# Two fused transformer layers on one core: the opening rebuilt, and five small moves in the order of the work

## The chip, the cores and the metric

The kernel runs on one core of one Trainium2 chip. The metric is the device time of one execution in microseconds (us), as the median of several runs. The five engines are PE (TensorE, matmuls), DVE (VectorE), ACT (ScalarE), POOL (GpSimd) and SP (SyncE, which here only issues DMAs and waits).

## What is computed

The input `x` is 8 sequences of 256 tokens with 256 features, so 2048 tokens in float32.

```python
# layer 0
xn = layernorm(x)
q, k, v = split(xn @ Wqkv.T + b)              # 16 query heads of 16, one key/value head
attn = softmax(mask(q @ k.T / 4)) @ v         # causal
hid = silu(qlinear(xn, wq_gate)) * qlinear(xn, wq_up)   # 704 wide, W = (int - 128) * scale
x = x + attn @ out_w.T + out_b + qlinear(hid, wq_down)
# layer 1
xn = layernorm(x)
q, k, v = (xn @ (codes * scales) + b for each)          # 16 heads of 128, 4-bit codes, scales per 32
x = x + softmax(q @ k.T / sqrt(128)) @ v @ (wo_codes * wo_scales) + bo \
      + sum over the 2 best of 16 experts of w_e * expert_e(xn) + shared(xn)
# an expert and the shared network: (silu(t @ w1.T) * (t @ w3.T)) @ w2.T
```

Products are taken in the float32r format with each operand split in a "high" part (rounded) and a "low" part (the rest): high·high + high·low + low·high. So most tiles are produced twice, the high part on ACT and the low part on DVE or POOL.

## The kernel before

**Opening (L143 to L280).** A staging block, closed by a barrier of all engines, loads the raw weights and makes the working weights: SP issues the loads (L206 to L219, with `x` last, L211), POOL 17 small loads of columns (L226) and the memsets, ACT the high parts, DVE the conversions of the quantized weights (L264, L266, L272) and the low parts (L278). `raw_int` is one buffer that holds the gate, the up and then the shared weights in turn. Only after the block do the statistics and the normalisation of the first tokens run (L668 to L681).

**Layer 0 (`stage_layer0`)** works through 4 turns of 512 tokens, each of 24 steps. A step is one unit of attention: scores on PE (L897, L899), the row maximum on DVE (L792), exponentials on ACT (L553), transposes on PE (L907), their high and low parts on ACT (L561) and DVE (L796), and the product with the values (L923 to L925). Beside them tables place further items at steps: `FFN_AT` the feed-forward tiles, `OUT_AT` the output projections (L974 on), `XN1_AT` and `NORM_AT` the second normalisation, `BACK_AT` the shared network, sums and router logits of the turn before (L847, L868, all in the one bank `ps_b`). The items of the next turn (transposed tokens `xT`, queries `q`, keys and values `kv`) are placed at steps 16, 18, 19 and 21. The queries go through memory to change their layout: `store_q` (L437) writes them to `d_q_scr`, `load_q` (L445) reads them back into `q3`, three DMAs for each half.

SP's queue holds all of it in one order. Beside the queries it carries `chunk(n)`, 16 a turn: it stores the finished split weights of layer 1 (L424) and loads codes and scales of the chunk after next (L412, L413), which POOL splits (L514, L516, L518). POOL also makes `rstd` (L507) and the low part of the hidden tiles (L522). `chunk_of` gives the step of each chunk: in the last turn chunk n at step n.

**Layer 1 (`stage_second`)** runs 64 heads (16 for each of four token blocks). The end of layer 0's last turn, its shared network among it, is handed out over heads 0 to 2. From head 16 the experts run beside the heads: the routed tokens lie in tiles of 128 slots, and each tile passes the phases X (transposes, L1692), U, H and D (up and gate, transposes, down), at six slots a head, 48 tiles in 32 heads. In an even head slot 4 holds an X. ACT and DVE take its result as `xTe` (L1361, L1453) and, just before, the attention output as `oT` (L1420, L1446).

## Time and profile before

| | us |
|---|---|
| runs shown: median (lowest to highest of 3) | 1205.67 (1202.24 to 1207.03) |
| the profiled execution, its own time | 1202.86 |
| its span | 1201.1 |
| PE busy in it | 1080.2 (90%) |
| DVE, ACT, POOL busy | 836.8, 686.4, 497.0 |
| granted TensorE clock, mean | 0.981 |

By stage, PE's busy time stands so: nothing in the first 39.2 us; 58.42 of 70.0 in the rest of turn 0 from 61 to 131; 89.14 of 97.8 in turn 1, 86.93 of 94.3 in turn 2, 91.56 of 107.8 in turn 3 with its flush; 39.63 of 51.3 from 430.9 to 482.2 (heads 0 to 2); then 129.76 of 133.8, 413.40 of 423.0 (the expert stage) and 152.72 of 162.0.

How to read it: busy time says where an engine works, not what bounds. PE is the busiest engine, and where it waits, the row of the wait names the instruction that ended it. The profiled execution is 2.81 us below the median of the runs.

### The profile page before, as it was taken

Reading aid. Unit: us, or ns where it says so; the run is one execution under the profiler, and the core shown is the slowest. Engines: PE = TensorE matmul, PEld = TensorE weight load, DVE = VectorE, ACT = ScalarE, POOL = GpSimd, SP = SyncE. Lnnn points to the kernel's source line nnn. Section 1 sums busy time; section 2 is a strip of 40 time slices with the busy share of each in tenths; the row PEclk is TensorE's granted clock in tenths of the full one; section 3 lists DMA queues with packets and bytes.
Section 4 is the critical chain, followed back from the end, with each engine's and each line's share of the span. In section 5 each row is a group of like instructions: output and inputs, shape, how many; then the busy total and the mean of one; then the engine's idle time right before and its main releaser. Section 6 shows DMA issues by size and latency. Waiting matters only on the chain.

```text
span 1201.1 us, 21567 instructions
## 1 busy us (share of the span) xinstructions
PE 1080.2 (90%) x7522; PEld 990.8 (82%) x7522; DVE 836.8 (70%) x1613; ACT 686.4 (57%) x1918; POOL 497.0 (41%) x566
## 2 busy tenths in 40 slices
PE   0688899999889887999999999999999999999997
PEld 0477777888878776888889999998999999999996
DVE  3557578687676555788777767776767776777775
ACT  1266566466556443555566666666666666565553
POOL 6246455345456300000783434344434344388500
PEclk9989899999989999999999999999999999999999
DMA  6565863764765506653453445444444543233230
GB/s 159 113 142 156 162 189 99 182 169 152 173 157 186 180 18 204 175 194 128 144 168 119 147 135 161 144 134 125 144 138 130 167 144 113 95 112 102 75 106 19
DMA packets 148558, 166.89 MB, mean 139 GB/s; under 512 B 14082, under 2 KB 114723, under 8 KB 148387
## 3 DMA queue, kind: packets, MB, share of 16 engines
q1 hardware_dynamic: 144834, 157.10, 45.3%
q0 software_dynamic: 3616, 8.40, 2.2%
q8 instruction: 62, 1.02, 0.4%
q14 instruction: 46, 0.37, 0.1%
HBM read 116.70 MB, written 48.76 MB: 138 GB/s over the span
## 4 chain that ended last, share of the span: by engine, by line
PE 57%; DVE 19%; ACT 7%; POOL 4%; issue 4%; DMA 3%; SPq 2%; DVEq 0%; POOLq 0%; ACTq 0%
PE ps_m L1647 21%; PE ps_s L1647 9%; PE ps_t L1647 4%; PE ps_b L1647 3%; POOL d_xs L1300 3%; DVE probs_a L1623 3%; PE ps_c L1647 3%; ACT probs L553 2%; PE ps_b L847 2%; PE ps_t L1763 2%; PE ps_c L1763 2%; DMA scales<-d_scales 2%; PE ps_t L907 2%; DVE neg_max L792 2%; ACT probs_a L1412 2%
## 5 line engine op out<-in xcount | busy, mean ns | idle before, releaser
L1647 PE MATMUL ps_m<-xTa,w_qk 128*128 128x512 f32 x768 | 199.2, 399 | 3.8 <-DVE v L1468 1.6
L1412 ACT ACTIVATE probs_a<-ps_s,neg_max_a 128x256 f32<-128x256 f32 x256 | 118.0, 473 | 145.1 <-DVE neg_max_a L1615 145.1
L1647 PEld LDWEIGHTS ps_m<-xTa,w_qk 128*128 128x128 f32 x768 | 137.7, 189 | 33.6 <-issue 4.9
L553 ACT ACTIVATE probs<-ps_s,neg_max 128x128 f32<-128x128 f32 (+1 forms) x256 | 104.8, 421 | 58.8 <-DVE neg_max L792 57.5
L1313 POOL CAST we_down<-raw_down_e 88x512 fp32r<-88x512 f32 x48 | 29.3, 610 | 231.0 <-DMA raw_down_e<-in_we_down 231.0
L1615 DVE TENSOR_REDUCE neg_max_a<-ps_s 128x2 f32<-128x512 f32 x128 | 88.1, 691 | 51.7 <-PE ps_s L1647 50.0
L1647 PE MATMUL ps_m<-w_v,xTa 128*128 128x256 f32 x768 | 106.1, 288 | 0.0
L561 ACT ACTIVATE pT<-ps_t 128x512 fp32r<-128x512 f32 x96 | 57.6, 600 | 83.8 <-PE ps_t L907 83.0
L1647 PE MATMUL ps_t<-pTa,v 128*128 128x256 f32 x768 | 103.5, 284 | 0.0
L1647 PE MATMUL ps_s<-kTa,qTa 128*128 128x256 f32 x768 | 102.9, 283 | 0.3 <-DVE kTa L1446 0.2
L1647 PEld LDWEIGHTS ps_s<-kTa,qTa 128*128 128x128 f32 x768 | 96.7, 191 | 1.0 <-DVE kTa L1446 0.9
L1647 PEld LDWEIGHTS ps_t<-pTa,v 128*128 128x128 f32 x768 | 96.9, 191 | 0.1
L1647 PEld LDWEIGHTS ps_m<-w_v,xTa 128*128 128x128 f32 x768 | 95.9, 191 | 0.0
L1623 DVE TENSOR_TENSOR probs_a<-probs_a,ps_s 128x512 f32<-128x512 f32 x128 | 88.0, 688 | 4.4
L514 POOL TENSOR_TENSOR parts<-codes,scales 128x256 fp32r<-128x256 f32 x64 | 48.1, 751 | 97.8 <-DMA scales<-d_scales 97.5
L1446 DVE SCALAR_TENSOR_TENSOR qTa<-ps_m,columns,qTa 128x512 fp32r<-128x512 f32 x64 | 47.9, 748 | 51.1 <-ACT qTa L1387 50.7
L1309 POOL TENSOR_TENSOR we_up<-raw_up,we_up 128x704 fp32r<-128x704 f32 x48 | 81.8, 1705 | 2.5 <-ACT we_up L1355 2.5
L796 DVE TENSOR_TENSOR pT<-ps_t,pT 128x512 fp32r<-128x512 f32 x96 | 65.8, 685 | 16.2 <-ACT pT L561 15.9
L792 DVE TENSOR_REDUCE neg_max<-ps_s 128x2 f32<-128x512 f32 (+1 forms) x96 | 65.4, 682 | 13.7 <-PE ps_s L899 13.7
L1446 DVE SCALAR_TENSOR_TENSOR kTa<-ps_m,columns,kTa 128x512 fp32r<-128x512 f32 x64 | 48.0, 750 | 35.8 <-ACT kTa L1392 35.8
L1300 POOL DMA_INDIRECT d_xs<-rows_s,slot x32 | 31.8, 993 | 99.1 <-DVE slot L1510 89.6
L1387 ACT ACTIVATE qTa<-ps_m,columns 128x512 fp32r<-128x512 f32 x64 | 44.2, 690 | 49.0 <-PE ps_m L1647 49.0
(245 smaller groups left out, 2829.5 us busy)
## 6 DMA issues: line engine op xcount, KB each, us to landing
w_qk<-d_w_head SPq DMA_DIRECT2D x64, 512.0 KB, 3.9
raw_up<-in_we_up SPq DMA_DIRECT2D x48, 352.0 KB, 3.6
d_w_head<-parts SPq DMA_DIRECT2D x128, 128.0 KB, 2.4
raw_down_e<-in_we_down SPq DMA_DIRECT2D x48, 176.0 KB
codes<-in_w_codes SPq DMA_DIRECT2D x64, 128.0 KB
scales<-d_scales SPq DMA_DIRECT2D x64, 128.0 KB
q<-d_q_scr SPq DMA_DIRECT2D x24, 256.0 KB, 6.9
d_xs<-zeros SPq DMA_DIRECT2D x16, 384.0 KB, 5.3
```

Of the source, the lines that this page charges most:

```text
L514: pool.tensor_tensor(parts[0][:, b, :], codes[:, b, :], scales[:, b, :], ALU.mult).then_inc(w_own, 1)
L553: last = act.activation(probs[:, g % 3, a * w:(a + 1) * w], ps_s[g % 2][:, a * w:(a + 1) * w], ACT.Exp, bias=neg_max[:, g % 2, a:a + 1], s ...
L561: act.activation(pT[0][:, g % 2, :], ps_t[:], ACT.Copy).then_inc(t_high.sem, 1)
L792: dve.tensor_reduce(neg_max[:, g % 2, 0:nh], ps_s[g % 2][:].rearrange("p (h k) -> p h k", h=nh), AX.X, ALU.max, negate=True).then_inc(max_ ...
L796: dve.tensor_tensor(pT[1][:, g % 2, :], ps_t[:], pT[0][:, g % 2, :].bitcast(F32), ALU.subtract)\
L1300: pool.indirect_dma_start(dram["xs"], bass.IndirectOffsetOnAxis(ap=slots[k][:, t:t + 1], axis=0), rows[:, t, :], None).then_inc(sent, 16)
L1309: pool.tensor_tensor(we_up[1][:, b, :], raw_up[:, b, :], we_up[0][:, b, :].bitcast(F32), ALU.subtract).then_inc(up_ok, 1)
L1412: last = act.activation(probs[:, s, t, :], ps_s[s][:, t * SEQ:(t + 1) * SEQ], ACT.Exp, bias=neg_max[:, s, t:t + 1], scale=1.0, accum_out=s ...
L1446: dve.scalar_tensor_tensor(out=dst, in0=src, scalar=bias, in1=high.bitcast(F32), op0=ALU.add, op1=ALU.subtract).then_inc(signal, 1)
L1615: dve.tensor_reduce(neg_max[:, s, :], ps_s[s][:].rearrange("p (t k) -> p t k", t=2), AX.X, ALU.max, negate=True).then_inc(max_ok, 1)
L1623: dve.tensor_tensor(probs[:, s], probs[:, s], ps_s[s][:, 0:2].unsqueeze(2).to_broadcast([P, 2, SEQ]), ALU.mult)\
L1647: last = pe.matmul(out, lhs[i], rhs[j], start=start and n == 0, stop=stop and n == 2, skip_group_check=True)
```

## The change

1. **Opening.** The staging block and its barrier are gone. The host hands over each weight as one contiguous tile, so there are 14 loads in the order of use, all on SP: `x` in two halves, the query/key/value weights, the small columns as one tile, gate, up, the block scales, and then the weights that are needed later. Gate and up have buffers of their own. The weights of the output projection, of the shared network and of the router, and the down weights, are made in steps 0 to 7 of turn 0 (`late_parts`). DVE scales the first 8 rows of the block scales between the statistics and the normalisation; SP stores the scales and waits for the store before it loads the first two chunks.
2. **Queries.** The next turn's `q` items move from steps 18 and 19 to 17 and 18, `store_q` and `load_q` with them. The second sum and `store_sum` move a step up as well.
3. **Chunks of the last turn.** Chunks 0 to 3 at steps 0 to 3, none at 4 and 5, chunks 4 to 15 at steps 6 to 17.
4. **Two banks.** The shared network of the last turn takes `ps_m[2]` and `ps_b` in turn.
5. **Expert rows.** In even heads ACT and DVE take slot 4 (X) ahead of `oT`.
6. **47 tiles** in place of 48.

```diff
-    with ExitStack() as staging:
...
-            dve.wait_ge(raw_in, FIRST)
-            dve.tensor_scalar(w_gate[:], raw_int[:], ZERO_POINT, None, ALU.subtract).then_inc(prep_dve, 1)
...
-            for n, (raw, high, low) in enumerate(splits):
...
+        for dst, name, landed in ((raw_qkv, "w_qkv", qkv_in), (small, "small", qkv_in), (raw_gate, "w_gate", gate_up_in),
+                                  (raw_up, "w_up", gate_up_in)):
+            sp.dma_start(dst[:], dram[name]).then_inc(landed, 16)
+        sp.dma_start(block_scales[:], dram["w_scales"].rearrange("m a b n -> (m a b) n")).then_inc(scales_in, 16)
+        late_loads = [(raw_down, "w_down"), (raw_o, "w_o"), (raw_ob, "out_b"), (raw_s2, "w_s2"), (raw_gw, "w_gw"), (raw_s13, "w_s13")]
...
-        sp.wait_ge(zero_ok, 1)
+        sp.wait_ge(scaled, 1)
+        sp.dma_start(dram["scales"].rearrange("m a b n -> (m a b) n"), block_scales[:]).then_inc(scales_out, 16)
+        sp.wait_ge(scales_out, 16)
         for n in range(2):
             load_chunk(n)
...
+        dve.wait_ge(scales_in, 16)
+        dve.tensor_scalar(block_scales[0:D // BLOCK, :], block_scales[0:D // BLOCK, :], HD1 ** -0.5, None, ALU.mult).then_inc(scaled, 1)
         normalise(0, tiles_of(x_in[:, 0]), tiles_of(xn), ln_done)
...
+            if g == 0:
+                dve.wait_ge(late_in, 16 * LATE_LOADS)
+                dve.tensor_scalar(w_down[:], raw_down[:], ZERO_POINT, None, ALU.subtract).then_inc(down_ready, 1)
+            if LATE_AT < g <= LATE_AT + len(late_parts):
+                n = g - LATE_AT - 1
+                raw, (high, low) = late_parts[n]
+                dve.wait_ge(late_high, n + 1)
+                dve.tensor_tensor(low, raw, high.bitcast(F32), ALU.subtract).then_inc(late_ready, 1)
...
-            for n, item in zip((16, 16, 18, 19, 21), (("xT", p + 1, 0), ("xT", p + 1, 1), ("q", p + 1, 0), ("q", p + 1, 1), ("kv", p + 1, 0))):
+            for n, item in zip((16, 16, 17, 18, 21), (("xT", p + 1, 0), ("xT", p + 1, 1), ("q", p + 1, 0), ("q", p + 1, 1), ("kv", p + 1, 0))):
...
-            return n if n < CHUNKS else None
+            return n if n < 4 else n - 2 if 6 <= n < CHUNKS + 2 else None
...
+        return ps_m[-1] if p == TURNS - 1 and back_count(p, n) % 2 != back_count(p, 0) % 2 else ps_b
...
+            if E and not odd:
+                after_slot(slot(g, 4))
             if back:
...
-            if E:
-                after_slot(slot(g, 5 if odd else 4))
+            if E and odd:
+                after_slot(slot(g, 5))
...
-SLOT_TILES = -(-(TOP_K * TOKENS + EXPERTS * (P - 1)) // P)
-SLOT_TILES += SLOT_TILES % 2
+SLOT_TILES = (TOP_K * TOKENS + EXPERTS * (P - 1)) // P
```

Where the change moves instructions, three places in the order of the engines' programs stand here; line numbers of the changed kernel differ.

SP, steps 18 and 19 of turn 1 before (`d_q_scr` is the memory copy of the queries, `d_xs` the cleared rows of the experts, `d_w_head` the split weights, `d_x` the sums of the turn before):

```order
L437 DMA d_q_scr<-sT 128x2x256 x2
L420 DMA d_xs<-zeros 128x3x256
L424 DMA d_w_head<-parts 128x2x128 x2
L412 DMA codes<-in_w_codes 128x256
L413 DMA scales<-d_scales 128x1x256
L456 DMA d_x<-x 128x1024
L437 DMA d_q_scr<-sT 128x2x256 x2
L445 DMA q<-d_q_scr 16x16x256 x3
```

and steps 17 and 18 now:

```order
L335 DMA d_q_scr<-sT 128x2x256 x2
L354 DMA d_x<-x 128x1024
L335 DMA d_q_scr<-sT 128x2x256 x2
L343 DMA q<-d_q_scr 16x16x256 x3
L318 DMA d_xs<-zeros 128x3x256
L322 DMA d_w_head<-parts 128x2x128 x2
L310 DMA codes<-in_w_codes 128x256
L311 DMA scales<-d_scales 128x1x256
```

The stores and the load of the queries now stand together, with only the sum's store between them; the chunk with its cleared rows comes behind.

PE, the end of the last shared network, in head 2 (`w_s` the shared weights, `sT` its hidden tile, `w_out` and `oT` the output of layer 1's heads), before:

```order
L847 MATMUL ps_b<-xn1T,w_s 128x512 x12
L1763 MATMUL ps_t<-ident,probs_a 128x128 x4
L1763 MATMUL ps_c<-ident,probs_a 128x128 x4
L847 MATMUL ps_b<-w_s,sT 128x256 x36
L1647 MATMUL ps_b<-w_out,oT 128x256 x6
L1647 MATMUL ps_m<-w_out,oT 128x256 x6
```

and now:

```order
L824 MATMUL ps_m<-xn1T,w_s 128x512 x6
L824 MATMUL ps_b<-xn1T,w_s 128x512 x6
L1760 MATMUL ps_t<-ident,probs_a 128x128 x4
L1760 MATMUL ps_c<-ident,probs_a 128x128 x4
L824 MATMUL ps_m<-w_s,sT 128x256 x18
L824 MATMUL ps_b<-w_s,sT 128x256 x18
L1644 MATMUL ps_b<-w_out,oT 128x256 x6
L1644 MATMUL ps_m<-w_out,oT 128x256 x6
```

The order of the products is the same; of two neighbours each now has a bank of its own.

DVE, an even head of the expert stage (`gated_e`, `h_fe` belong to phase H, `v` to the head), before:

```order
L1456 SCALAR_TENSOR_TENSOR gated_e<-tanh_e,ps_m 128x176
L1459 SCALAR_TENSOR_TENSOR h_fe<-ps_m,gated_e 128x176
L1446 SCALAR_TENSOR_TENSOR oT<-ps_t,columns,oT 128x512
L1453 TENSOR_TENSOR xTe<-ps_c,xTe 128x256
L1468 TENSOR_TENSOR v<-ps_m,v 128x512
```

and now:

```order
L1451 SCALAR_TENSOR_TENSOR gated_e<-tanh_e,ps_m 128x176
L1454 SCALAR_TENSOR_TENSOR h_fe<-ps_m,gated_e 128x176
L1448 TENSOR_TENSOR xTe<-ps_c,xTe 128x256
L1441 SCALAR_TENSOR_TENSOR oT<-ps_t,columns,oT 128x512
L1463 TENSOR_TENSOR v<-ps_m,v 128x512
```

`xTe` and `oT` have changed places; ACT's program changes in the same way.

## Rows read from the trace of the kernel before

**Rows 1.** Stretches of the span (the windows view): length, then each engine's busy us, clock, DMA.
```profile
0.00:39.20 39.20, 0.00 (x0) 0.01 (x1) 15.54 (x26) 6.00 (x11) 22.02 (x35) 1.00 0.52 139
61.00:131.00 70.00, 58.42 (x402) 53.13 (x402) 48.52 (x100) 47.79 (x169) 36.15 (x47) 0.93 0.62 153
616.00:1039.00 423.00, 413.40 (x3002) 390.19 (x3001) 299.82 (x591) 272.59 (x700) 180.24 (x157) 1.00 0.44 137
```

**Rows 2.** Timeline of DVE in the opening: start, length, line, operation, wait.
```profile
17.63 4.93 DVE L264 TENSOR_SCALAR w_gate<-raw_int 128x1408 fp32r<-128x1408 int32 x1 [12.03 <-DMA raw_int<-in_wgateT]
26.69 0.89 DVE L266 TENSOR_SCALAR w_up<-raw_int 128x1408 fp32r<-128x1408 int32 x1 [4.13 <-DMA raw_int<-in_wupT]
...
35.46 1.41 DVE L668 BATCH_NORM_STATS2 stats<-x_in 128x6 f32<-128x256 f32 x4 [0.69 <-PEq L143]
...
38.66 1.38 DVE L681 TENSOR_SCALAR xn<-x_in,mv,rstd 128x256 f32<-128x256 f32 x4 [1.18 <-POOL rstd L507]
...
48.70 0.75 DVE L691 SCALAR_TENSOR_TENSOR sT<-ps_m,bq,sT 128x512 fp32r<-128x512 f32 x1 [1.42 <-ACT sT L568]
```

**Rows 3.** Timeline of SP's queue, then of PE, where the first queries pass.
```profile
47.30 3.04 SPq L437 DMA_DIRECT2D d_q_scr<-sT  x4
...
61.06 0.47 PE L897 MATMUL ps_s<-mask_r,ident_r 128*128 128x512 f32 x1 [0.62 <-issue]
```

**Rows 4.** Windows view of the end of the weight preparation.
```profile
29.90:34.80 4.90, 0.00 (x0) 0.00 (x0) 3.73 (x7) 2.13 (x4) 0.00 (x0) 1.00 0.23 83
```

**Rows 5.** What PE waited for from turn 1 to the flush.
```profile
PE ps_c L923 <- DVE ctx_f L766: 8.3, 4, 4.6
PE ps_s L897 <- issue: 6.3, 2, 3.3
...
PE ps_s L897 <- DVE xn1T L689: 2.6, 1, 2.6
...
PE ps_m L974 <- issue: 2.0, 1, 2.0
```

**Rows 6.** Timeline of SP's queue before turn 2's queries land.
```profile
217.63 1.46 SPq L437 DMA_DIRECT2D d_q_scr<-sT  x2
222.47 1.31 SPq L445 DMA_DIRECT2D q<-d_q_scr  x3
```

**Rows 7.** Timeline of POOL at step 5 of turn 3.
```profile
354.48 0.74 POOL L514 TENSOR_TENSOR parts<-codes,scales 128x256 fp32r<-128x256 f32 x1 [3.12 <-DMA scales<-d_scales]
...
356.79 0.55 POOL L507 TENSOR_TENSOR rstd<-var_eps,minus_half 128x1 f32<-128x1 f32 x1
```

**Rows 8.** Windows view of stretches at low clock, then of the first three steps.
```profile
132.70:142.90 10.20, 8.72 (x36) 8.14 (x37) 1.54 (x3) 2.00 (x9) 4.37 (x6) 0.50 0.61 158
231.70:235.10 3.40, 3.40 (x17) 3.17 (x15) 1.38 (x2) 1.61 (x8) 1.14 (x2) 0.50 0.43 135
327.30:334.10 6.80, 6.80 (x31) 6.25 (x29) 2.30 (x4) 2.00 (x9) 4.87 (x7) 0.50 0.40 112
358.00:364.80 6.80, 4.95 (x19) 4.69 (x20) 5.34 (x10) 3.65 (x10) 5.47 (x8) 0.50 0.51 141
135.70:147.20 11.50, 11.50 (x61) 10.62 (x61) 5.31 (x12) 5.06 (x21) 4.91 (x8) 0.69 0.70 115
232.60:242.60 10.00, 10.00 (x66) 9.17 (x66) 6.55 (x15) 5.64 (x22) 5.43 (x8) 0.88 0.52 115
```

**Rows 9.** What PE waited for in heads 0 to 2.
```profile
PE ps_b L847 <- DVE gated_s L721: 3.7, 3, 1.4
PE ps_b L847 <- DVE sT L716: 2.2, 1, 2.2
```

**Rows 10.** What PE waited for in the expert stage.
```profile
PE ps_c L1647 <- DVE xTe L1453: 8.2, 15, 0.5
```

**Rows 11.** Timeline of DVE in one even head of the expert stage.
```profile
706.96 0.74 DVE L1446 SCALAR_TENSOR_TENSOR oT<-ps_t,columns,oT 128x512 fp32r<-128x512 f32 x1
707.62 0.41 DVE L1453 TENSOR_TENSOR xTe<-ps_c,xTe 128x256 fp32r<-128x256 f32 x1
```

More of the change, by code:

```diff
@@ L116, in stage_layer0 @@
     w_v = sb("w_v_l0", [P, DC, 2, HD0], R32)
-    bq = sb("bq", [P, DC])
-    bk = sb("bk", [48, 1])
-    bv = sb("bv", [P, 2, HD0])
-    s_gate = sb("s_gate", [P, len(HT)])
-    s_up = sb("s_up", [P, len(HT)])
+    small = sb("small", [P, SMALL])
+    bq, bk = small[:, 0:DC], small[0:48, DC:DC + 1]
+    s_gate, s_up = (small[:, DC + 1 + i * len(HT):DC + 1 + (i + 1) * len(HT)] for i in range(2))
+    bv = small[:, SMALL - 2 * HD0:].rearrange("p (i d) -> p i d", i=2)
     half_gate = sb("half_gate", [P, len(HT)])
@@ L486, in sync @@
                 store_normed(p - 1)
-            if n == (18 if p + 1 < TURNS else 17) and p:
+            if n == 17 and p:
                 store_sum(p - 1)
@@ L858, in shared @@
                 pe.wait_ge(hs_low.sem, hs_low.at(0, len(ST) * (p + 1)))
[L859 removed]
+            pe.wait_ge(b_done.sem, b_done.at(0, back_count(p, n) - (p == TURNS - 1 and n > 0)))
+            out = back_bank(p, n)
             if kind == "ffs":
@@ L862, in shared @@
                 for c in range(DC):
-                    last = product3(ps_b[:], [w[:, c, at:at + P] for w in w_s13], [x[:, c, :] for x in xn1T],
+                    last = product3(out[:], [w[:, c, at:at + P] for w in w_s13], [x[:, c, :] for x in xn1T],
                                     c == 0, c == DC - 1)
@@ L867, in shared @@
                     for a in range(2):
-                        last = pe.matmul(ps_b[:], w_gate1[:, c, :], xn1T[a][:, c, :], start=(c + a == 0), stop=(c + a == DC))
+                        last = pe.matmul(out[:], w_gate1[:, c, :], xn1T[a][:, c, :], start=(c + a == 0), stop=(c + a == DC))
             else:
@@ L1627, in _ @@
                 flush(l0_step, g, 4 if odd else 3)
+            if E and not odd:
+                after_slot(slot(g, 4))
             if back:
@@ L1630, in _ @@
                 low(oT[1][:], ps_t[0][:], oT[0][:], columns[:, 2, (g - 1) % H:(g - 1) % H + 1], o_done)
-            if E:
-                after_slot(slot(g, 5 if odd else 4))
+            if E and odd:
+                after_slot(slot(g, 5))
             flush(l0_step, g, 5 if odd else 4)
@@ L1879, with tiled @@
     g = lambda name: _np.asarray(inputs[name])
+    wqkv, bqkv = g("L0_attn_Wqkv_w").T, g("L0_attn_Wqkv_b")
+    chunked = lambda w: w.reshape(DC, P, -1).transpose(1, 0, 2)
+    def tiled(w, at, padding):
+        tiles = _np.stack([w[a:a + P] for a in at], 1)
+        tiles[0:at[-2] + P - at[-1], -1] = padding
+        return tiles
     halves = lambda w, rows: w.reshape(DC, HEADS1 // 2, rows, D).transpose(0, 2, 1, 3).reshape(DC, rows, FEAT)
```

303 lines of the change are left out of this document (147 added, 156 removed).

## The prediction, made before the changed kernel had run

> **What bounds the kernel now.** I read the windows by stage first, then what PE waited for in each, then the timelines around the longest waits. PE does nothing in the first 39.2 us, while the DMA engines are busy for 0.52 of the time [rows 1]: that stretch is bound by loads and by the order in which they are used, not by PE. In the expert stage PE is busy for 413.40 of 423.00 us at clock 1.00 [rows 1]: there only PE's own work and its remaining waits count. Between lie the turns, where PE is the bound except for a few waits, and some of those are followed by a stretch at half the granted clock [rows 5, 8]. So the question for each part is which wait of PE it takes away, and what is late next. A measurement of this kernel can tell about 0.5%, 6 us, from no change.
>
> **The opening.** In the rows DVE waits 12.03 us for the gate weights and 4.13 for the up weights, which share a buffer, and statistics start only at 35.46, normalisation at 38.66 [rows 2]. None of it needs those weights. Now `x` is loaded first. What the normalisation waits for is the block scales, the seventh load, since DVE scales them ahead of it. Up to them the queue carries 512 KB of `x`, 410 of query/key/value weights, 24 of small columns, 721 each of gate and up and 262 of scales: 2.65 MB. At 139 GB/s with the engines 0.52 busy [rows 1], full engines move about 267 GB/s, so 9.9 us; with some 2 us of start they land near 12, and with the scaling and the root the normalisation starts near 13.2, 25.5 us sooner than 38.66. From there the path to the first scores is what it was: 48.70 + 0.75 − 38.66 = 10.8 us to the second half of the queries [rows 2], then the store (the first is issued at 47.30), the loads, and scores at 61.06 [rows 3]. One thing is new on SP: it stores the queries behind `scales_out` and four chunk loads. The later weights (2.31 MB) stand ahead of the scales' store: 8.7 us more by the same rate, so `scales_out` near 20.6, chunk loads until some 22.7, and the queries are ready at 13.2 + 10.8 = 24.0. SP is there 1.3 us before they are. I take **−25.0**. The bounds: if only `x` were waited for, the normalisation could start near 5, −33; if loads moved at 139 GB/s throughout, `scales_out` would come near 38 and the store of the queries near 40 in place of 47.30: −7.
>
> DVE took 4.93 us for the gate weights beside POOL's memsets and 0.89 for the same operation on the up weights without them [rows 2]. The new memsets on POOL are smaller (8 of 16 planes of `q3` go to ACT and DVE) and run in the first microseconds, before DVE converts, so I cost this at nothing.
>
> **Work moved into turn 0.** The late lows that now fall in steps 2 to 7, and the highs on ACT, took 3.73 us of DVE and 2.13 us of ACT in the stretch where most of them stand [rows 4]; the down weights add one conversion like that of up, 0.89 [rows 2]. So about 4.6 us of DVE work join a turn where DVE is busy for 48.52 of 70.00 us and PE for 58.42 [rows 1]. Below: 0, if all falls into DVE's idle 21 us. Above: all of DVE's and all of ACT's, some 7. I take **+2.5**, as PE is nearer to its bound than DVE here, but DVE ends most of PE's waits.
>
> In the one case above, POOL and DVE together ran 5.5 times as long on DVE as DVE alone [rows 2]; the late lows will run beside POOL's splits, and in the opening they ran with POOL idle (0.00 in [rows 4]). The Trainium skill ("SBUF — State Buffer", section "SBUF: two separate sides") says that a DVE operation with two inputs in SBUF and a POOL operation that reads SBUF take one port pair as a lock, and the loser waits for the whole instruction; the late lows are of that kind, and it speaks against this change. No row here shows that pair by itself. By that rule the term would be +6.9 in place of +2.5, six waits of 0.74 on top: a rival below.
>
> **Queries a step sooner.** At the start of turns 1 to 3 PE waited 6.3 us in two cases put down to nothing and 2.6 in one put down to DVE [rows 5]; all three stand at the first scores of a turn, which need `q3`. On SP the second store of the queries goes out at 217.63 and the load behind it only at 222.47, 4.84 later [rows 6]. A step takes 70.00/24 = 2.9 us in turn 0 and near 4 in the later ones (97.8/24 by the table above); the waits are 2.6 to 3.3 long. So one step sooner is just enough, and the chunk's store and the cleared rows, which stood between the stores of the queries, stand behind the load now. What is late next is nothing of the queries' chain: `xT` stays at step 16. I take all **−8.9**; bounds 0 and −8.9.
>
> **Chunks of the last turn.** The longest wait for `ctx_f`, 4.6 us [rows 5], is at step 6 of turn 3. POOL waited 3.12 us for the scales of a split and made `rstd`, which the second normalisation needs, only behind it, at 356.79 [rows 7]. With no chunk at steps 4 and 5 that `rstd` has no split ahead of it that can be late: **−4.6**. The output projection at step 17 waited 2.0 [rows 5] behind the hidden tile's low part, which stood behind the last split; with the same splits two steps later this is the less certain: **−2.0**, bounds −2.0 and +4 (one more late split, as the 3.12 here plus the split itself).
>
> **Clock.** Four stretches at clock 0.50, the lower of the two levels, stand behind those waits: 10.2, 3.4, 6.8 and 6.8 us, 27.2 in all, with PE busy through nearly all of them [rows 8]. What low clock costs comes from the same steps at two shares of it: the first three steps of turn 1 took 11.50 us at 0.69 (7.1 us low), those of turn 2 10.00 at 0.88 (2.4 us low): 1.5 us for 4.7, 0.32 per low us. So 27.2 × 0.32 = 8.7; I take **−8.0**; bounds 0 (the falls move elsewhere) and 13.6 (all of it is PE at half speed). The Trainium skill ("TensorE: Matmul & The Clock Gate", section "HAM oscillation — how this bites in real kernels") prices throttled time at 1 − 1.2/2.4, one half. By that rule this term is −13.6 and the time 5.6 us lower; the rows above speak for less, since DVE and ACT do not slow down with PE.
>
> **Two banks.** In heads 0 to 2 PE waited 3.7 us in three for `gated_s`, that is until DVE had emptied the one bank, and 2.2 for `sT` [rows 9]. With a second bank the next product runs while DVE empties the first: 3.7 goes. `sT` is data: its chain through ACT and DVE stays, but starts earlier by part of it; I count 0.8. **−4.5**; bounds −2 and −5.9.
>
> **Expert rows.** In 15 even heads PE waited 0.5 us, 8.2 in all, for `xTe` before a D phase [rows 10]. On DVE `oT` (0.74) stood ahead of `xTe` (0.41) [rows 11], so swapping them brings `xTe` forward by 0.7, more than the wait. `oT` then ends later by 0.4, and the output projection that uses it follows in the next head. **−8.2**; bounds −8.2 and 0 (`oT` takes over as the late one).
>
> **47 tiles.** A tile is 16 of the 3002 matmuls of the stage, 413.40 × 16/3002 = 2.2 us of PE: **−2.2**. The count is the upper bound of what 16 experts can need, so nothing else changes.
>
> **Sum.** −25.0 + 2.5 − 8.9 − 4.6 − 2.0 − 8.0 − 4.5 − 8.2 − 2.2 = −60.9. The profiled execution took 1202.86, so 1142.0; it lay 2.81 below the median of the runs, so **1145** is predicted.
>
> **Rivals.**
> - *The opening is bound by the scales.* The scales' store is queued behind 2.31 MB that nobody needs yet, and SP waits for it with the queries' store behind. SP's margin is 1.3 us; a third less bandwidth (180 GB/s) puts `scales_out` near 29.5, the store of the queries near 31.5 in place of 24, and the gain down to 17.5: 1152. At the bound of −7 it is 1163. For it: DMA was at 0.52 over the old opening. Against: there the queue was empty for long stretches because one buffer was reused. Chance 0.2.
> - *Moved work is exposed.* DVE was stretched beside POOL in [rows 2]; if each of the six late lows is held for one operation of a split, 6 × 0.74 [rows 7] = 4.4 gives 1149, and if ACT's highs and DVE's own 4.6 come on the path whole, +9 gives 1154. Against: DVE is idle for 21 of 70 us. Chance 0.13. The lock that the skill's page states, above, would be its cause.
> - *The queries still land late*, or the waits go and the low clock stays: load by load they compete with the chunk's stores. Loses 8 (clock only) to 16.9 (both): 1153 to 1162. Here the change would not do what its second part says. Chance 0.13.
> - *Slower: the expert stage stalls on X.* DVE and ACT now wait for X's rows ahead of `oT`. If the rows of a tile came late, `oT` and then the output projection would stop in each of 16 pairs. A wait of 2 us or more was followed by 3.4 to 10.2 us of low clock in layer 0 [rows 8], 0.32 us each, so 2 + 0.32 × 6.8 = 4.2 us a pair and 67 in all: 1212. It decides from some 3.8 us a pair. Against: PE itself did X at that place in both orders and waited for nothing there, and the stage ran at clock 1.00 [rows 1]. Chance 0.03.
>
> **How the numbers follow.** The forecast, with its own range of 1137 to 1152, has 0.51. With the two nearer rivals and most of the third the range is 1128 to 1164: below lies the case of the clock at one half and an opening better by 10; above some 0.07 of the rivals and the slow case. Faster by over 0.5% (below 1199.6): 0.95, all cases but the last and a rest; within 0.5%: 0.02; slower: 0.03.
>
> **What would show it.** In the changed profile: first PE work near 13 and first scores near 36; `scales_out` before the queries are ready; no wait over 1 us at the first scores of turns 1 to 3, and none for `ctx_f` at step 6 of turn 3; clock above 0.95 in the first steps of the turns; no wait for `gated_s` in heads 0 to 2; no wait for `xTe` and PE's busy time in the expert stage at 98% or more. The prediction is wrong where the scores start after 45, where DVE's share of PE's waits in turn 0 grows by more than 5 us, or where a turn still starts with a wait of over 2 us.

## The result, and the profile after

| | us |
|---|---|
| runs before, median (lowest to highest, 10 runs) | 1203.29 (1201.19 to 1207.03) |
| runs after, median (lowest to highest of the other 8) | 1164.04 (1162.45 to 1167.74) |
| ratio, 95% interval | 0.9674 (0.9658 to 0.9689) |
| predicted | 1145, range 1128 to 1164 |
| span of the profiled execution, before and after | 1201.1 and 1163.2 |
| granted clock, before and after | 0.981 and 0.985 |

The kernel is 3.3% faster, as to the sign as forecast, but the gain is 38 us of the span where 60.9 were predicted; the median lies just above the top of the range. One of the nine executions after took 2648.97 us at full clock, for a reason that no trace shows, and is left out of the ratio.

The opening came nearly as predicted. DVE's timeline of the changed kernel (start, length, line, operation, wait):

```profile
13.58 1.22 DVE L739 TENSOR_SCALAR block_scales<-block_scales 8x2048 f32<-8x2048 f32 x1 [7.74 <-DMA block_scales<-in_w_scales]
14.72 1.36 DVE L626 TENSOR_SCALAR xn<-x_in,mv,rstd 128x256 f32<-128x256 f32 x4
```

and PE's:

```profile
15.26 2.21 PE L937 MATMUL ps_m<-ident,xn 128*128 128x128 f32 x8 [15.26 <-DVE xn L626]
...
37.71 0.47 PE L879 MATMUL ps_s<-mask_r,ident_r 128*128 128x512 f32 x1 [1.10 <-DMA q<-d_q_scr]
```

DVE normalises at 14.72 in place of 38.66 [rows 2], after 7.74 us of waiting for the block scales, and the scores start at 37.71 in place of 61.06 [rows 3]: −23.4, against −25.0 in the sum.

The windows of turns 0 and 1 (from the first score of a turn to that of the next) and of the stretch from head 16 to 48 (columns as in [rows 1]):

```profile
39.00:112.00 73.00, 58.40 (x400) 52.55 (x398) 52.99 (x106) 51.13 (x176) 38.38 (x48) 0.93 0.64 159
112.00:210.00 98.00, 88.28 (x604) 79.13 (x604) 71.95 (x143) 59.35 (x194) 47.27 (x60) 0.97 0.60 158
588.00:1000.00 412.00, 409.77 (x2988) 388.05 (x2987) 298.50 (x588) 270.88 (x696) 175.86 (x153) 1.00 0.45 139
```

Turn 0 takes 73 us as before (72.9 from first score to first score), turn 1 98.0 (96.9 before), while in the expert stage PE is idle for only 2.2 us. The table follows one instruction through both traces, the row maximum on DVE that belongs to each step (in layer 1, to each head): how much earlier it starts in the changed kernel.

| point | earlier by, us | what happened since the point above |
|---|---|---|
| turn 0, step 0 | 23.8 | the opening |
| turn 0, step 23 | 19.5 | 4.3 lost in the turn |
| turn 1, step 0 | 23.7 | 4.2 won: no wait at the turn's start |
| turn 1, step 6 | 26.1 | 2.4 won: no low clock behind it |
| turn 1, step 7 | 22.4 | 3.7 lost at step 6 |
| turn 1, step 23 | 20.3 | 2.1 lost |
| turn 2, step 0 | 22.5 | 2.2 won at the start |
| turn 2, step 23 | 20.8 | 1.7 lost, at step 6 |
| turn 3, step 0 | 22.9 | 2.1 won at the start |
| turn 3, step 6 | 26.0 | 3.1 won, low clock |
| turn 3, step 18 | 30.3 | 1.9 won at step 6, 2.0 at step 17 |
| turn 3, step 23 | 21.5 | 8.8 lost at steps 18 to 20 |
| layer 1, head 2 | 28.6 | 7.1 won: 5.6 from head 1 to head 2, two banks; 1.5 ahead of it, where the trace before has 3.4 at low clock |
| layer 1, head 16 | 28.7 | |
| layer 1, head 49 | 39.5 | 10.8 won: expert rows and 47 tiles |
| end of the span | 37.9 | 1.6 lost behind the last head |

So the opening delivered nearly what was predicted, the banks and the experts a little more. Within the turns the sum had −21.0 (+2.5 − 8.9 − 4.6 − 2.0 − 8.0); measured is +2.3, from 23.8 earlier to 21.5 earlier. That is the whole miss: 23.3 us, of 23.0 in the span. The waits of PE say where (layer 0's turn 1, turn 3, heads 0 to 2, expert stage; line, what it waited for, us in total, times, longest):

```profile
PE ps_c L905 <- DVE ctx_f L711: 5.9, 2, 5.1
...
PE ps_c L905 <- DVE ctx_f L711: 9.3, 2, 6.6
...
PE ps_m L966 <- issue: 1.5, 1, 1.5
...
PE ps_m L824 <- DVE sT L661: 2.2, 1, 2.2
...
PE ps_m L1644 <- POOL we_up L1302: 1.0, 1, 1.0
PE ps_s L1644 <- POOL we_up L1302: 0.9, 2, 0.5
```

The waits at the first scores of turns 1 to 3 [rows 5] are gone, and so are those for `gated_s` [rows 9] and `xTe` [rows 10]. But the waits for `ctx_f`, 8.3 us in four over turns 1 to 3 before [rows 5], are now 5.9 in turn 1, 4.0 in turn 2 and 9.3 in turn 3, the longest 6.6. They arise at two places.

**Step 6 of turn 1.** POOL's timeline there:

```profile
134.83 0.74 POOL L437 TENSOR_TENSOR parts<-codes,scales 128x256 fp32r<-128x256 f32 x1 [5.36 <-DMA scales<-d_scales]
...
137.26 0.72 POOL L437 TENSOR_TENSOR parts<-codes,scales 128x256 fp32r<-128x256 f32 x1
...
139.54 0.54 POOL L430 TENSOR_TENSOR rstd<-var_eps,minus_half 128x1 f32<-128x1 f32 x1
```

`rstd` at 139.54 stands behind two splits, and the first of these waited 5.36 us for its scales. DVE's normalisation waits for `rstd`, and `ctx_f` stands behind it in DVE's program. This is the picture of [rows 7]. In the kernel before it was in turn 1 too, but the step came just late enough for it; POOL there:

```profile
161.95 0.56 POOL L507 TENSOR_TENSOR rstd<-var_eps,minus_half 128x1 f32<-128x1 f32 x1
```

The longest wait of PE for `ctx_f` around step 6 was 1.4 us then, in turn 1 as in turn 2. Now step 6 comes 26.1 us earlier and `rstd` only 22.4, and the wait has grown by the 3.7 between them. At step 6 of turns 1, 2 and 3 `rstd` starts 22.4, 21.3 and 27.9 us earlier than before, and step 7 of these turns comes earlier by the same 22.4, 21.3 and 27.9: `rstd` sets it in all three.

**The tail of turn 3.** SP, DVE and PE, each from its timeline:

```profile
378.56 5.03 SPq L322 DMA_DIRECT2D d_w_head<-parts  x4
383.64 0.48 SPq L354 DMA_DIRECT2D d_x<-x  x1
```

```profile
386.74 0.43 DVE L724 TENSOR_TENSOR x<-x_in,both_f 128x256 f32<-128x256 f32 x1 [5.57 <-DMA d_x<-x]
...
387.96 0.42 DVE L711 TENSOR_TENSOR ctx_f<-ps_c,rinv_t 128x256 f32<-128x256 f32 x1
```

```profile
388.53 0.55 PE L905 MATMUL ps_c<-pT,v_wide 128*128 128x256 f32 x1 [6.58 <-DVE ctx_f L711]
```

SP's `d_x<-x` is the store of the previous turn's sums; DVE overwrites the same tile with `x<-x_in,both_f` and must wait for it. Chunk 15, now at step 17, is ahead of it in SP's program, and SP waits there for the last split on POOL. The store goes at 383.64, DVE gets on at 386.74 after 5.57 us, `ctx_f` follows at 387.96 and PE after 6.58 us. In the kernel before chunk 15, at step 15, was ahead of that store as well, and the store went no sooner behind the last split; SP, then DVE:

```profile
404.65 0.49 SPq L456 DMA_DIRECT2D d_x<-x  x1
...
411.41 0.42 DVE L779 TENSOR_TENSOR x<-x_in,both_f 128x256 f32<-128x256 f32 x1
```

But there DVE came to the tile only at 411.41 and did not have to wait. The last split ended at 403.70 before and ends at 382.69 now, 21.0 us earlier, while step 18 comes 30.3 earlier. So it is the picture of step 6 again: the steps have come forward by more than POOL's splits.

**Clock.** Three of the stretches at half clock in the changed kernel:

```profile
139.71:146.54 6.83, 3.90 (x17) 3.84 (x18) 5.08 (x9) 3.02 (x9) 5.11 (x6) 0.50 0.68 177
385.47:395.71 10.24, 7.18 (x31) 6.77 (x32) 4.12 (x11) 1.32 (x5) 0.54 (x1) 0.50 0.87 283
1150.06:1153.47 3.41, 3.41 (x18) 3.41 (x17) 1.39 (x2) 1.19 (x2) 0.00 (x0) 0.50 0.00 0
```

The first two stand behind the two waits just shown. Up to head 2 the kernel has 30.7 us at low clock against 44.4 before: a net 13.7 less, where 27.2 were to go [rows 8], and 3.4 of the 13.7 lay in head 0, where PE's waits are the same in both. The third is in the last head, where the same wait of 2.28 us before the last transposes was followed by full clock in the trace before; it is the 1.6 us lost at the end.

### The profile page after: what moved, and what is told of

It is laid out like the page before. It is cut to its first block, busy times and chain, and to the rows that moved or that the text cites. A ratio compares the mean times of both kernels' runs of the same rounds, so it can differ in the third digit from the quotient of the medians.

```text
span 1163.2 us, 21474 instructions
## 1 busy us (share of the span) xinstructions
PE 1071.5 (92%) x7506; PEld 983.8 (85%) x7506; DVE 831.9 (72%) x1611; ACT 688.0 (59%) x1916; POOL 478.7 (41%) x544
## 4 chain that ended last, share of the span: by engine, by line
PE 57%; DVE 11%; DMA 11%; POOL 8%; ACT 5%; SPq 4%; issue 3%; DVEq 0%; POOLq 0%; ACTq 0%
PE ps_m L1644 24%; PE ps_s L1644 10%; DMA scales<-d_scales 7%; PE ps_t L1644 6%; PE ps_b L1644 3%; POOL d_xs L1293 3%; PE ps_c L1644 2%; ACT probs L476 2%; PE ps_t L1760 2%; PE ps_c L1760 2%; SPq L322 2%; PE ps_m L824 2%; DVE neg_max L761 1%; POOL parts L441 1%; PE ps_b L824 1%
## 5 line engine op out<-in xcount | busy, mean ns | idle before, releaser
L1306 POOL CAST we_down<-raw_down_e 88x512 fp32r<-88x512 f32 x47 | 28.6, 608 | 218.2 <-DMA raw_down_e<-in_we_down 218.2
L1644 PEld LDWEIGHTS ps_t<-pTa,v 128*128 128x128 f32 x768 | 96.9, 191 | 0.1
L905 PE MATMUL ps_c<-pT,v_wide 128*128 128x256 f32 x192 | 59.7, 311 | 19.2 <-DVE ctx_f L711 19.2
L889 PE MATMUL ps_t<-ident,probs 128*128 128x128 f32 x384 | 61.2, 284 | 13.5 <-DVE pT L765 13.4
```

What stands on the lines that cost most here:

```text
L889: last = pe.transpose(ps_t[:, b * P:(b + 1) * P], probs[:, g % 3, b * P:(b + 1) * P], ident[:])
L905: pe.matmul(out, vh, high, start=first, stop=False, skip_group_check=True)
L1644: last = pe.matmul(out, lhs[i], rhs[j], start=start and n == 0, stop=stop and n == 2, skip_group_check=True)
```

## The experiments

The ratio of each run is to the kernel before, with its 95% interval; the changed kernel's is 0.9674 (0.9658 to 0.9689), and 0.001 is 1.2 us. Shifts are of the row maxima, as in the table above, against the changed kernel unless another is named. A trace is one execution: in turn 0, which the edits of experiments 1, 2, 3 and 10 leave alone, their traces lose 1.2 to 2.0 us against the changed kernel's, with 6.8 us more at low clock. So a shift of 1 or 2 us in one trace shows little by itself.

**1. `sum_first`: the store of the sums ahead of the chunk.**

```diff
+            if n == 17 and p:
+                store_sum(p - 1)
             if chunk_of(p, n) is not None:
                 chunk(p * CHUNKS + chunk_of(p, n))
...
-            if n == 17 and p:
-                store_sum(p - 1)
```

> The changed kernel, with SP's store of the sums (d_x<-x) at step 17 of a turn put ahead of that step's chunk. Theory A: in the last turn the chunk at step 17 makes SP wait for the last split on POOL (to 382.69) and so holds the store of the sums to 383.64; DVE then waits 5.57 us for it at 386.74 before x<-x_in,both_f, and PE 6.58 us for ctx_f at 388.53, with a stretch at half clock behind it. With the store first the DVE wait is under 1 us, the PE wait goes, and the kernel takes 6 to 10 us less than the changed kernel: ratio to the kernel before 0.959 to 0.963 (changed kernel 0.9674). Rival B: POOL's late splits themselves hold the tail (rstd and the hidden tile's low part stand behind them): then under 2 us change, ratio 0.966 to 0.968, and the PE wait for ctx_f stays over 4 us.

1157.57 us, ratio 0.9636 (0.9611 to 0.9661). SP's timeline, then what PE waited for from step 8 of turn 3 on:

```profile
376.21 0.88 SPq L322 DMA_DIRECT2D d_w_head<-parts  x2
377.13 0.49 SPq L354 DMA_DIRECT2D d_x<-x  x1
379.78 0.87 SPq L322 DMA_DIRECT2D d_w_head<-parts  x2
```

```profile
PE ps_c L905 <- DVE ctx_f L711: 2.6, 1, 2.6
```

The store goes at 377.13, ahead of the last chunk's at 379.78, and PE's wait falls from 6.58 to 2.6. The time falls at the place expected: turn 3 ends 8.4 us sooner, of which 2.1 were there already at step 17; 6.3 belong to the tail. The mechanism is theory A's, and the wait is not over 4 us as rival B had it. The gain in the runs, 0.0038 or 4.6 us, is a little under A's 6 to 10, with an interval that reaches into them. What is left of the wait is the store's own landing, for which DVE still waits 1.62 us.

**2. `chunks_old`: chunks of the last turn at steps 0 to 15.**

```diff
-            return n if n < 4 else n - 2 if 6 <= n < CHUNKS + 2 else None
+            return n if n < CHUNKS else None
```

> The changed kernel with the chunks of the last turn back at steps 0 to 15. Theory A: the wait at the tail (6.58 us for ctx_f) goes, since the store of the sums has no chunk ahead of it, but the wait at step 6 comes back, 3 to 6 us in place of under 2; the sum is 0 to 6 us less than the changed kernel, ratio 0.962 to 0.967. Rival B (the two steps without chunk were worth their 4.6 and more, the tail would be as late without them): 3 to 6 us more than the changed kernel, ratio 0.970 to 0.973.

1162.97 us, ratio 0.9678 (0.965 to 0.9706). PE's wait at step 6 of turn 3:

```profile
PE ps_c L905 <- DVE ctx_f L711: 9.7, 1, 9.7
```

It is 9.7 us, more than either theory had, and 4.6 in the kernel before [rows 5]: the earlier the turn starts, the longer it waits there for the same chunks. The two steps without chunk took 7 us off that (step 7 of turn 3 is 5.6 us later without them, 1.4 earlier at step 6), and the tail gave all of it back: by step 23 the two kernels are level within 0.2 us. The ratio lies between the two theories. A's reason was wrong: the store of the sums stands behind the last chunk here too and goes at 381.72, but the hidden tile's low part stands behind the last split again on POOL, and PE waits 3.0 us at the output projection (L966, put down to nothing). So the tail is late in both orders, and part 3 of the change is worth nothing as it stands, and some 5 us with experiment 1 (1157.57 against 1162.97).

**3. `mid_chunks`: no chunk at steps 2 to 5 of turns 1 and 2 either.**

```diff
+    MID = (0, 1, 6, 7, 8, 9, 10, 12, 13, 14, 15, 16, 18, 19, 21, 22)
...
+        if p:
+            return MID.index(n) if n in MID else None
```

> The changed kernel with no chunk at steps 2 to 5 of turns 1 and 2 too (chunks at steps 0, 1, 6 to 10, 12 to 16, 18, 19, 21, 22). Theory A: the waits for ctx_f at step 6 of turns 1 and 2 (5.1 and 3.2 us in the changed kernel, none there before) stand behind a rstd on POOL that is held by two splits whose scales land late; without these splits the waits go, with part of the low clock behind them: 5 to 9 us less than the changed kernel, ratio 0.960 to 0.963. Rival B: the DMAs as a whole are late in these turns, so that the chunks, packed closer, stall POOL elsewhere (before the statistics at steps 11 and 12): under 2 us or slower, ratio 0.966 to 0.970.

1156.47 us, ratio 0.9625 (0.9601 to 0.9648). Between steps 6 and 7 turn 1 gains 5.0 us and turn 2 3.3, and PE's waits for `ctx_f` there are gone, so the late splits ahead of `rstd` were the cause. In turn 3 PE's waits stay (step 6, then the tail):

```profile
PE ps_c L909 <- DVE ctx_f L715: 2.3, 1, 2.3
...
PE ps_c L909 <- DVE ctx_f L715: 5.8, 1, 5.8
```

At the start of turn 3 2 us are lost again, and won back at its tail; 8.4 us stand at the trace's end, 5.9 in the runs (0.0049), as theory A had it.

**4. `q_old`: the queries back at steps 18 and 19 in the changed kernel**, their store, their load and the second sum with them.

```diff
-            for n, item in zip((16, 16, 17, 18, 21), (("xT", p + 1, 0), ("xT", p + 1, 1), ("q", p + 1, 0), ("q", p + 1, 1), ("kv", p + 1, 0))):
+            for n, item in zip((16, 16, 18, 19, 21), (("xT", p + 1, 0), ("xT", p + 1, 1), ("q", p + 1, 0), ("q", p + 1, 1), ("kv", p + 1, 0))):
...
```

> The changed kernel with the next turn's queries back at steps 18 and 19, their store and load too, and the second sum a step later. Theory A: the waits of 2.6 to 3.3 us at the first scores of turns 1 to 3 come back, but the splits then have that time, so the waits for ctx_f at step 6 of turns 1 and 2 (5.1 and 3.2) shrink by as much: the sum is within 5 us of the changed kernel, ratio 0.967 to 0.971, with the low clock back behind the turn's start. Rival G: the two are independent: 9 us more and the clock on top, ratio 0.975 or over.

1164.37 us, ratio 0.9688 (0.9664 to 0.9712). What PE waited for at the start of turn 1 and then at its step 6:

```profile
PE ps_s L879 <- issue: 2.9, 1, 2.9
...
PE ps_c L905 <- DVE ctx_f L711: 1.3, 1, 1.3
```

The wait at the turn's start is back, and the one at step 6 has shrunk from 5.1 to 1.3. Turn 1 starts 3.4 us later and is level again at step 7. Turn 2 begins with the wait too and ends 2.4 us later than in the changed kernel; at the end of the span 1.9 are left. The waits trade places, as theory A had it.

**5. `q_only`: the queries a step sooner in the kernel before, and nothing else.** (The same lines the other way round.)

> The kernel before with only the queries a step sooner (items q at steps 17 and 18, their store and load, the second sum and its store), all else as before. Theory A: the waits of 3.3, 2.6 and 3.0 us at the starts of turns 1 to 3 go, but come back at step 6, where rstd stands behind splits that are paced by the DMAs: turns 1 and 2 gain a wait for ctx_f of 2 us or more there, turn 3's grows from 4.6 to 6 or more, and the kernel takes 0 to 5 us less than before, ratio 0.996 to 1.000. Rival G: the waits are independent and the low clock goes with them: 9 to 17 us less, ratio 0.986 to 0.993.

1200.6 us, ratio 0.9977 (0.9957 to 0.9997). The waits at the starts of the turns are gone. Those for `ctx_f` around step 6 of turns 1, 2 and 3:

```profile
PE ps_c L923 <- DVE ctx_f L766: 4.4, 2, 4.1
...
PE ps_c L923 <- DVE ctx_f L766: 2.0, 1, 2.0
...
PE ps_c L923 <- DVE ctx_f L766: 8.4, 1, 8.4
```

The longest were 1.4, 1.4 and 4.6 before; now they are 4.1, 2.0 and 8.4. Against the kernel before, step 1 of turn 3 is 5.3 us earlier and step 7 1.7. Of the 8.9 us of waits, and of the low clock behind them, 2 to 3 arrive: 2.2 in the span, 2.8 in the runs (0.23%; by the interval 0.4 to 5.2). This settles the step that failed, on the kernel that the prediction spoke of.

**6. `late_twice`: each late low on DVE made twice.**

```diff
-                dve.tensor_tensor(low, raw, high.bitcast(F32), ALU.subtract).then_inc(late_ready, 1)
+                dve.tensor_tensor(low, raw, high.bitcast(F32), ALU.subtract).then_inc(late_once, 1)
+                dve.wait_ge(late_once, n + 1)
+                dve.tensor_tensor(low, raw, high.bitcast(F32), ALU.subtract).then_inc(late_ready, 1)
```

> The changed kernel with each of the six late lows on DVE in steps 2 to 7 made twice (the same values twice, the second behind the first). Theory C: this work lies on the path in turn 0, so some 4.4 us more of it makes the turn 3 to 5 us longer from its first step to its last (70.8 us in the changed kernel, 66.5 before), and the ratio to the kernel before goes from 0.9674 to 0.970 or over. Rival D: the 4.3 us that turn 0 lost come from the chunks' splits at the DMAs' pace; DVE has room: under 1.5 us more in the turn and the same time.

1167.55 us, ratio 0.9708 (0.9681 to 0.9735), an interval that overlaps the changed kernel's. Turn 0 grows by 5.5 us from its first step to its last, with 5.2 us more in the late lows (9.9 against 4.8). But it also has 18.5 us at low clock against 10.2. At the price that turn 0 shows in experiments 1, 2, 3 and 10 (1.2 to 2.0 us for 6.8 at low clock) that is 1.5 to 2.4 of the 5.5, which leaves 3.1 to 4.1 for the work; this is an estimate. So the work lies on the path for more than half of its length, nearer theory C than rival D; that all of it does is not shown. In turn 1 the kernel gets 3.0 of the 5.3 us back, since that turn then waits less for its chunks, and at head 0 of layer 1 it is 0.7 behind.

**7. `spread`: the late parts on every second step.**

```diff
-            if LATE_AT < g <= LATE_AT + len(late_parts):
-                n = g - LATE_AT - 1
+            if LATE_AT < g <= LATE_AT + 2 * len(late_parts) and g % 2 == 0:
+                n = (g - LATE_AT - 1) // 2
...
```

ACT's highs are spread in the same way.

> The changed kernel with the late weight parts on every second step (ACT's highs at steps 1, 3, ..., 11 and DVE's lows at 2, 4, ..., 12) in place of steps 1 to 7. In the changed kernel turn 0's first step started 23.8 us earlier than before and its last 19.5 us earlier, so the turn lost 4.3 us, most of it at steps 7 to 10. Theory C: the lows on DVE, stacked on consecutive steps and stretched beside POOL's splits (1.38 us beside a split against 0.88 without), cause it; spread out, the turn loses 1 to 3 us in place of 4.3 and the ratio to the kernel before is 0.965 to 0.967 (changed kernel 0.9674). Rival D: the loss comes from POOL's splits, which now fall into steps 2 to 10 at the pace of the DMAs and hold up the feed-forward's low parts: no change from the spreading, 0.967 to 0.968.

1161.94 us, ratio 0.9654 (0.9639 to 0.967), an interval that overlaps the changed kernel's. The ratio lies in theory C's range, but the turn does not show what C said: at steps 8 to 12 of turn 0 it is up to 1.3 us earlier and from step 13 on level again. Its trace has 3.4 us more at low clock in that turn, which can hide 0.6 to 1.0 us by the same estimate. That spreading them helps was not shown.

**8. `x_last`: `oT` ahead of `xTe` again.**

```diff
-            if E and not odd:
-                after_slot(slot(g, 4))
             if back:
...
-            if E and odd:
-                after_slot(slot(g, 5))
+            if E:
+                after_slot(slot(g, 5 if odd else 4))
...
```

The edit stands in ACT's and in DVE's program alike.

> The changed kernel with the order of oT and xTe in even heads as before (oT first). Theory A: the 0.5 us wait for xTe returns in each of 15 to 16 pairs: 8 to 11 us more than the changed kernel, ratio 0.974 to 0.977. Rival B: the gain of the expert stage (10.8 us between heads 16 and 48) comes from the tile less and from an earlier start of loads: under 4 us more, ratio 0.967 to 0.971.

1170.38 us, ratio 0.9747 (0.9719 to 0.9775). PE's longest sum of waits in the expert stage:

```profile
PE ps_c L1640 <- DVE xTe L1446: 8.1, 15, 0.5
```

8.1 us in 15, as before [rows 10]; from head 16 to head 49 the kernel loses 9.6 us. Theory A.

**9. `one_bank`: the last shared network on one bank.**

```diff
-        return ps_m[-1] if p == TURNS - 1 and back_count(p, n) % 2 != back_count(p, 0) % 2 else ps_b
+        return ps_b
```

> The changed kernel with the last shared network on one bank. Theory A: the waits for gated_s (3.7 us in 3) come back between heads 0 and 2: 4 to 6 us more, ratio 0.971 to 0.973. Rival H: the heads' chain through DVE sets these heads anyway: under 2 us more.

1168.55 us, ratio 0.9707 (0.9684 to 0.9731). PE in heads 0 to 2:

```profile
PE ps_b L824 <- DVE gated_s L666: 3.7, 3, 1.4
```

The 3.7 us are back, and between heads 1 and 2 the kernel loses 6.8 us; a stretch of 3.4 us at low clock, at 452.23, lies there too. The ratio says 4.0 us, theory A's.

**10. `tiles48`: 48 tiles.** (`SLOT_TILES` rounded up.)

> The changed kernel with 48 tiles in place of 47. The stage from head 16 to head 48 shows the price of a tile: 1 to 2.5 us longer there than in the changed kernel (412 us from head 16 to head 48), all of it in the last heads with experts; PE busy 2.2 us more. If the tile was hidden, the stage is as long and heads 46 to 48 are unchanged.

1168.32 us in one run. From head 16 to head 49 it is 1.8 us longer, 1.1 of it from head 46 on; the tile was not hidden.

**11. `scales_first`: the block scales loaded behind `x`, their store ahead of the later weights.**

```diff
+        sp.dma_start(block_scales[:], dram["w_scales"].rearrange("m a b n -> (m a b) n")).then_inc(scales_in, 16)
         for dst, name, landed in ((raw_qkv, "w_qkv", qkv_in), (small, "small", qkv_in), (raw_gate, "w_gate", gate_up_in),
...
+        sp.wait_ge(scaled, 1)
+        sp.dma_start(dram["scales"].rearrange("m a b n -> (m a b) n"), block_scales[:]).then_inc(scales_out, 16)
         late_loads = [(raw_down, "w_down"), (raw_o, "w_o"), (raw_ob, "out_b"), (raw_s2, "w_s2"), (raw_gw, "w_gw"), (raw_s13, "w_s13")]
```

> The changed kernel with the block scales loaded right behind x, and their store issued ahead of the later weights. In the changed kernel DVE waited 7.74 us for the block scales, to 13.58, before it normalised. Theory E: that wait is all that sets the start, so normalisation starts near 7 to 8 in place of 14.72, the scores near 31 to 33 in place of 37.7, and the kernel takes 4 to 7 us less: ratio 0.961 to 0.964. Rival F: the query weights, now behind the scales, and the store of the scales behind gate and up hold it: scores no earlier than 36, under 2 us.

1158.74 us, ratio 0.964 (0.9623 to 0.9657). Normalisation starts at 8.05, 6.7 us sooner, but the first scores only 2.5 (35.19 in place of 37.71). SP's timeline:

```profile
16.79 3.14 SPq L335 DMA_DIRECT2D d_q_scr<-sT  x4
25.60 2.79 SPq L343 DMA_DIRECT2D q<-d_q_scr  x6
```

The store of the queries goes at 16.79, and the loads that wait for its landing only at 25.60; in the changed kernel that took 4.8 us (23.45 to 28.28). Here the later weights were issued shortly ahead of the store (8.36 to 11.28); whether they hold it is the next experiment's question. Neither theory had it whole: the wait moved to the next DMA.

**12. `open2`: besides, the later weights (but for the down weights) behind the queries' loads, the late parts from step 3 on every second step.**

> The run with the scales ahead (scales_first), and besides: of the later weights only the down weights are loaded before the queries are stored, the rest behind the queries' loads, and the late parts start at step 3 on every second step. In scales_first normalisation came 6.7 us sooner but the first scores only about 2.3: the store of the queries, issued at 16.79, let the loads go only at 25.60, 8.8 us later in place of 4.8. Theory E2: that store was queued behind 1.5 MB of later weights in the DMA queues; without them it lands in 2 to 5 us, first scores near 31 in place of 37.7, and the kernel takes 5 to 8 us less than the changed kernel: ratio 0.961 to 0.963. Rival F2: the store is slow for another reason (its layout, the chunk loads next to it): loads still go 7 us or more behind it, and the time is as scales_first or slower, 0.964 and over.

1159.07 us, ratio 0.9641 (0.9613 to 0.967). SP's timeline:

```profile
16.84 2.67 SPq L336 DMA_DIRECT2D d_q_scr<-sT  x4
21.95 2.79 SPq L344 DMA_DIRECT2D q<-d_q_scr  x6
```

5.1 us between the two, and the first scores 6.0 us sooner than in the changed kernel (31.68), as theory E2 had it; but turn 0 gives back 0.7 us and turn 1 1.2, and in this execution heads 1 and 2 lose 2.9 us in two stretches at low clock that the changed kernel does not have. The time is that of `scales_first`.

**13. `combo2`: 1, 3 and 12 together.**

> sum_first, mid_chunks and open2 together. Theory: the three places are apart, so the gains add: 6.6 us at the tail of turn 3, 8.7 at step 6 of turns 1 and 2, 5 to 8 in the opening, less the part by which an earlier turn runs into chunks that are not earlier (mid_chunks lost 2 us at the start of turn 3): 1144 to 1150 us, ratio 0.951 to 0.957. Rival: the DMAs pace layer 0 as a whole, so that a gain in one turn is waited for in the next: 1152 and over, ratio 0.958 or more.

1148.54 us, ratio 0.9556 (0.953 to 0.9583): 4.4% under the kernel before and 1.2% under the changed one, inside the theory's range: the gains add. PE's longest waits for `ctx_f` in turn 3, at step 6 and at the tail:

```profile
PE ps_c L911 <- DVE ctx_f L717: 2.1, 1, 2.1
...
PE ps_c L911 <- DVE ctx_f L717: 2.2, 1, 2.2
```

**14. `combo3`: `combo2` with the chunk at step 3 of the last turn taken away too.**

```diff
-            return n if n < 4 else n - 2 if 6 <= n < CHUNKS + 2 else None
+            return n if n < 3 else n - 3 if 6 <= n < CHUNKS + 3 else None
```

> combo2 with one chunk less at the start of the last turn (chunks 0 to 2 at steps 0 to 2, none at 3 to 5, chunks 3 to 15 at 6 to 18). Theory: the wait of 2.3 to 2.9 us for ctx_f at step 6 of turn 3, which is the split at step 3 ahead of rstd, goes: 2 to 4 us less than combo2. Rival: the last chunk, a step later, holds the layer's end (the hidden tile's low part, the loads of layer 1): same or slower than combo2.

1150.12 us, ratio 0.9557 (0.9528 to 0.9585): no difference from `combo2`. Between steps 6 and 7 of turn 3 it wins 2.4 us against the changed kernel where `combo2` wins 0.6. From there to step 23 it wins 2.3 where `combo2` wins 5.8; PE's longest wait at the tail:

```profile
PE ps_c L911 <- DVE ctx_f L717: 6.0, 1, 6.0
```

In `combo2` it was 2.2. The store of the sums goes at 369.42 right behind a chunk's stores and loads, which the edit moved there, and DVE gets on 5.5 us later; in `combo2` it goes at 365.91 behind stores alone, and DVE gets on 3.1 us later. So the later chunk holds the layer's end, as the rival had it, if through SP and not through POOL. What else `combo3` loses, in turn 0, at the start of turn 3 and in head 0, lies where the edit changes nothing.

## Why the prediction was wrong

- **Opening, −25.0: right.** −23.4 at the first scores. The normalisation is held by the block scales, as said; `scales_out` was no bound, as chunk loads were issued at 19.68 and the queries' store at 23.45.
- **Moved work, +2.5: mis-sized.** +4.3 in turn 0, nearly all of the 4.6 us of DVE work, where I took half. Experiment 6 bears out that more than half of such work lies on the path. That DVE's idle 21 us are at other moments is my reading and not shown. The bounds, 0 and 7, held it.
- **Queries a step sooner, −8.9: this step failed.** "What is late next is nothing of the queries' chain" was true and the wrong question. The next thing late was `rstd` at step 6, behind splits that wait for their scales, in all three turns. I had read that mechanism from [rows 7] in turn 3 and not carried it to the turns that would now come earlier; my three signs of being wrong did not look there, and none of them came. Experiment 5 puts the part's worth at 2 to 3 us on the kernel before, experiment 4 at about 2 on the changed one.
- **Chunks of the last turn, −4.6 and −2.0: failed by a place not looked at.** The gap at steps 4 and 5 took 7 us off step 6, more than predicted, because the wait had grown to 9.7 meanwhile. But I counted POOL's queue for the moved chunks and not SP's: the store of the sums stands there behind chunk 15, and so behind the last split, which came 21.0 us earlier where step 18 came 30.3. The tail lost 8.8 us where my bound was +4. Experiment 1 takes 6.3 of them away.
- **Clock, −8.0: followed the waits.** Where waits only moved, the low clock moved with them: a net 13.7 us went where 27.2 were to go. In experiment 1 the tail got 6.3 us shorter with 4.0 us less wait (6.6 to 2.6) and 6.8 us less low clock (10.2 to 3.4): 0.34 us per low us, near the 0.32 that I used; in the last head 3.41 low us cost 1.6, which is 0.46. The Trainium skill ("TensorE: Matmul & The Clock Gate", section "HAM oscillation — how this bites in real kernels") would make it 0.5; the traces here show less.
- **Two banks, −4.5: mis-sized.** −5.6 between heads 1 and 2, −6.8 by experiment 9, whose trace has 3.4 us at low clock there. The 3.7 for `gated_s` went as said. The 0.8 came from a wait for `x` on the same bank and not from `sT`, whose 2.2 stayed. PE's busy time there is 1.0 us less besides (21.88 to 20.84), which I had not counted; the clock was 1.00 in both.
- **Expert rows, −8.2, and 47 tiles, −2.2: right.** −10.8 for both; 9.6 and 1.8 by experiments 8 and 10.
- **The rivals.** "The queries still land late, or the waits go and the low clock stays" came nearest in size (1153 to 1162) and had the wrong mechanism: the queries landed in time. Whether the moved work was exposed by DVE and POOL holding each other up can be read from the six lows; here one of them alone, one beside a split, and that split:

```profile
57.39 0.88 DVE L812 TENSOR_TENSOR w_s<-raw_s,w_s 128x704 fp32r<-128x704 f32 x1
...
61.97 1.38 DVE L812 TENSOR_TENSOR w_s<-raw_s,w_s 128x704 fp32r<-128x704 f32 x1
```

```profile
62.57 1.37 POOL L437 TENSOR_TENSOR parts<-codes,scales 128x256 fp32r<-128x256 f32 x1
```

The same operation takes 0.88 at 57.39 and 1.38 beside the split, and the split's first operation 1.37 in place of about 0.73, so both are stretched. Of the six lows this is the only one stretched by more than 0.2 us, and all six together take 4.8 us against 3.8 in the opening before: on DVE the price was 1 us and not the rival's 4.4. The Trainium skill ("SBUF — State Buffer", section "SBUF: two separate sides") has the loser wait for the whole instruction. In this trace DVE, which started first at 61.97, is stretched too. The slower rival did not come: the expert stage ran at clock 1.00 throughout.

What stays open: how much of the moved work lies on the path and how much of turn 0's loss is POOL's splits, why turn 0 is level again from step 13 when the lows are spread, and why identical waits in the heads are followed by low clock in one kernel and not in the next.

## What to carry to other kernels

When a wait goes at one place, ask of every queue that runs at its own pace (here SP's chunks and POOL's splits) where the earlier engine will meet it next: the time is won only if that queue has slack too, and a part that is worth 9 us on paper can be worth 2 or 3. The trace before already says how much slack there is: where PE waited 1.4 us for `rstd` there was none left. When work is moved by some steps, write down what stands behind it in each in-order queue at the new place; one store behind one chunk cost as much here as the move won. Where a wait only moved, a stretch at low clock mostly moved with it in these traces, so the two are best counted as one item.
